# Performer's weights, constants and first moments made while the four-bit stage drains

## The edit

The tensors that the preparing block filled, and Performer's two output buffers, are allocated ahead of the four-bit stage and share no memory with it. The work of the preparing block and the first batch's moments and root are called in steps 21 and 22 of the four-bit pipeline. The preparing block is gone. In the Performer block the normalising of the first batch comes first and the two memsets behind it; GpSimd's root of the next batch moves from the beginning of a batch's loop body to the end of the one before.

```diff
+        last, first = slice((B - 1) * TB, B * TB), slice(0, TB)
+        first_moments, first_var_eps = Moments(core, "f_first", TB), sbuf("f_first_var_eps", [P, TB])
 
         def bank_of(n):
...
 
+            def first_roots():
+                pool.wait_ge(first_var_ready, 1)
+                pool.tensor_tensor(core.rstd[:, first], first_var_eps[:, :], core.minus_half[:, :], ALU.pow).then_inc(first_rstd_ready, 1)
+                ready.constants(pool)
+
...
+            pool.wait_ge(first_rstd_ready, 1)
 
         @block.vector
...
 
+            def first_statistics():
+                step = Tally(dve, first_step, first_moments.steps)
+                dve.wait_ge(x_updated, TB // G)
+                first_moments.take(dve, step, [x[:, j, :] for j in range(TB)])
+                first_moments.combine(dve, step, first_var_eps[:, :], EPS, mean=core.mean[:, first]).then_inc(first_var_ready, 1)
+                step.close()
+
             pipeline(dve, N, [(8, add_down), (4, split_n), (7, split_h(0)), (3, round_n), (6, round_h), (5, multiply(0)),
                               (7, split_h(1)), (2, scales_n), (5, multiply(1)), (5, scales_h)], SLOTS,
-                     fill={5: [(4, split_n), (3, round_n), (5, lambda t, s: last_statistics()), (5, multiply(0)), (2, scales_n),
+                     fill={N + 5: [(8, add_down), (7, split_h(0)), (7, lambda t, s: ready.split_proj(dve)), (6, round_h), (7, split_h(1))],
+                           N + 6: [(8, add_down), (7, split_h(0)), (7, lambda t, s: ready.low(dve, 0, 1, 2)), (7, split_h(1))],
+                           5: [(4, split_n), (3, round_n), (5, lambda t, s: last_statistics()), (5, multiply(0)), (2, scales_n),
                                (5, multiply(1)), (5, scales_h)],
                            6: [(4, split_n), (3, round_n), (5, multiply(0)), (6, round_h), (2, scales_n), (5, multiply(1)), (5, scales_h)]},
-                     between={2: low_weights(0, 1, 2, 3), 3: low_weights(4, 5, 6, 7), 5: low_weights(*range(WIDE_FILLS, FILLS))})
+                     between={2: low_weights(0, 1, 2, 3), 3: low_weights(4, 5, 6, 7), 5: low_weights(*range(WIDE_FILLS, FILLS)),
+                              N + 5: first_statistics, N + 6: lambda: ready.low(dve, 3)})
+            dve.wait_ge(first_var_ready, 1)
+            dve.wait_ge(ready.w_lo, len(ready.weights))
+            dve.wait_ge(ready.proj_step, 3)
 
         @block.scalar
...
-                              5: high_weights(*range(WIDE_FILLS, FILLS)), 9: lambda: act.wait_ge(last_rstd_ready, 2)})
+                              5: high_weights(*range(WIDE_FILLS, FILLS)), 9: lambda: act.wait_ge(last_rstd_ready, 2),
+                              N + 5: lambda: ready.high(act)})
 
         @block.tensor
...
+class PerformerReady:
+
+    def __init__(self, core, raw, ctx):
+        self.core, self.raw = core, raw
...
+        self.w = {n: pair(f"p_w{n}", [P, KD, D]) for n in "kvq"}
+        self.attn = [self.kept(f"p_attn{s}", [P, 2, D]) for s in range(2)]
+        self.wo = self.kept_pair("p_wo", [P, KD, D])
+        self.proj = pair("p_proj", [P, HC * M])
+        self.square_sum = sbuf("p_square_sum", [P, KD, HEADS])
+        self.keps = sbuf("p_keps", [P, P])
+        self.ones = sbuf("p_ones", [HEADS, P])
+        self.weights = (self.w["k"], self.w["v"], self.w["q"], self.wo)
+        core.ctx = outer
...
+    def constants(self, pool):
+        keps, ones, square_sum, made = self.keps, self.ones, self.square_sum, self.made
+        pool.memset(keps[:, :], KEPS).then_inc(made, 1)
+        pool.memset(ones[:, :], 1.0).then_inc(made, 1)
+
+        pool.memset(square_sum[:, :, :], 0.0).then_inc(made, 1)
+        pool.wait_ge(made, 3)
+        for c in range(KD):
+            pool.memset(square_sum[:, c, c * HC:(c + 1) * HC], 0.5 * DH ** -0.5).then_inc(made, 1)
+        pool.wait_ge(made, 3 + KD)
+        for c in range(KD):
+            part_c = square_sum[:, c, c * HC:(c + 1) * HC]
+            pool.affine_select(out=part_c, in_=part_c, compare_op=ALU.is_ge, fill=0.0, base=0,
+                               pattern=[[-DH, HC]], channel_multiplier=1).then_inc(made, 1)
+            pool.wait_ge(made, 4 + KD + 2 * c)
+            pool.affine_select(out=part_c, in_=part_c, compare_op=ALU.is_ge, fill=0.0, base=DH - 1,
+                               pattern=[[DH, HC]], channel_multiplier=-1).then_inc(made, 1)
+        pool.wait_ge(made, 3 + 3 * KD)
+
+    def split_proj(self, dve):
+        step, raw = Tally(dve, self.proj_step), self.raw
+        dve.wait_ge(raw.loaded, 16 * raw.LOADS)
+
+        step.add(dve.tensor_scalar(raw.proj[:, :], raw.proj[:, :], DH ** -0.25, None, ALU.mult))
+        step.wait()
+        split(dve, part(self.proj, slice(None)), raw.proj[:, :], step)
+
+    def low(self, dve, *ks):
+        for k in ks:
+            to = self.weights[k]
+            dve.wait_ge(self.w_hi, k + 1)
+            dve.tensor_tensor(to[1][:, :, :], self.raw.w[:, k], to[0][:, :, :].bitcast(F32), ALU.subtract).then_inc(self.w_lo, 1)
+
+    def high(self, act):
+        act.wait_ge(self.raw.loaded, 16 * self.raw.LOADS)
+        for k, to in enumerate(self.weights):
+            act.activation(to[0][:, :, :], self.raw.w[:, k], ACT.Copy).then_inc(self.w_hi, 1)
...
-        with ExitStack() as prep:
-            made, w_hi, w_lo, proj_step = (core.sem(f"p_{e}") for e in ("made", "w_hi", "w_lo", "proj_step"))
-            block = prep.enter_context(nc.Block())
-
-            @block.gpsimd
-            def _(pool):
-                pool.memset(keps[:, :], KEPS).then_inc(made, 1)
...
-            with pool.Fori(0, B) as b:
-                pool.wait_ge(var_ready, b + 1)
-                pool.tensor_tensor(rstd[:, bass.ds(b * TB, TB)], var_eps[:, :], core.minus_half[:, :],
-                                   ALU.pow).then_inc(rstd_ready, 1)
+            def batch(b):
                 pool.wait_ge(v_ready, b * 4 + 4)
...
                                        ALU.subtract).then_inc(k_shifted, 1)
+
+            with pool.Fori(0, B - 1) as b:
+                batch(b)
+                pool.wait_ge(var_ready, b + 1)
+                pool.tensor_tensor(rstd[:, bass.ds(b * TB + TB, TB)], var_eps[:, :], core.minus_half[:, :],
+                                   ALU.pow).then_inc(rstd_ready, 1)
+            batch(B - 1)
             mlp_layer.gpsimd(pool)
 
...
                 if tiles[0] == 0:
-                    ln.turn(b)
+                    ln.turn(b - 1)
                 for j in tiles:
                     ln.add(dve.bn_stats(moments.stats[:, j, :], x[:, bass.ds(b * TB + j, 1), :]))
...
             def normalise(b, tiles, wait_turned):
-                dve.wait_ge(rstd_ready, b + 1)
+                wait_count(dve, rstd_ready, b)
                 if wait_turned:
                     dve.wait_ge(n_turned, 4 * b)
...
                                     [:, :, r * VW:(r + 1) * VW]).then_inc(ctx_copied, 1)
 
+            normalise(0, range(TB), False)
             dve.memset(v[:, :, :, DH:VW], 1.0).then_inc(ones_set, 1)
             dve.memset(ctx_pair[:, :, :], 0.0).then_inc(ones_set, 1)
             dve.wait_ge(ones_set, 2)
-            statistics(0, range(TB))
-            combine(0)
-            normalise(0, range(TB), False)
             run(tail, merged, mlp_layer.Vector(mlp_layer, dve))(dve)
 
         @block.scalar
```

More of the change, by code:

```diff
@@ L807, in pipeline, with fp4_layer @@
     Pipeline(eng, turns, [phases], unroll, between, fill).run()
-def fp4_layer(core, dram, weights, performer_raw):
+def fp4_layer(core, dram, weights, performer_raw, ready):
     nc = core.nc
@@ L858, in fp4_layer @@
         last_moments, last_var_eps = Moments(core, "f_last", TB), sbuf("f_last_var_eps", [P, TB])
-        last = slice((B - 1) * TB, B * TB)
+        last, first = slice((B - 1) * TB, B * TB), slice(0, TB)
+        first_moments, first_var_eps = Moments(core, "f_first", TB), sbuf("f_first_var_eps", [P, TB])
         def bank_of(n):
@@ L877, in fp4_layer @@
         down_done, x_updated = sem("f_down_done"), sem("f_x_updated")
-        performer_raw.name_sems(core)
+        ready.name_sems()
+        first_step, first_var_ready, first_rstd_ready = sem("f_first_step"), sem("f_first_var_ready"), sem("f_first_rstd_ready")
         block = ctx.enter_context(nc.Block())
@@ L917, in _ @@
             pipeline(pool, N, [(6, divide_h), (6, restore_h), (3, restore_n), (2, divide_n)], SLOTS,
-                     between={7: clear_raw, 8: last_roots})
+                     between={7: clear_raw, 8: last_roots, N + 5: first_roots})
+            pool.wait_ge(first_rstd_ready, 1)
         @block.vector
@@ L1174, in load, with pair, kept, kept_pair @@
             sync.dma_start(self.proj[h * DH:(h + 1) * DH, h * M:(h + 1) * M], dram["p_projT"]).then_inc(self.loaded, 16)
-def performer_layer(core, dram, attn_dram, out_dram, raw, mlp_raw):
+class PerformerReady:
+    def __init__(self, core, raw, ctx):
+        self.core, self.raw = core, raw
```

(37 more changed lines are left out.)

## What the kernel has to compute

```python
x = x + _L0_attn_ref(_layernorm(x), Wq, Wk, Wv)
x = x + _L0_ffn_ref(_layernorm(x), w_gate, w_up, w_down)     # four-bit quantised inputs and weights
x = x + _L1_attn_ref(_layernorm(x), ...)                     # Performer attention, layer norm, MLP
x = x + _L1_ffn_ref(_layernorm(x), ...)                      # dequantised MLP

# of _L1_attn_ref, for 16 heads of 16:
q, k, v = split(video @ Wq.T + bq), split(video @ Wk.T + bk), split(video @ Wv.T + bv)
qp, kp = softmax_kernel(q, proj, True), softmax_kernel(k, proj, False)   # exp of features, 64 per head
out = (qp @ (kp^T @ v)) / (qp @ sum(kp))
attn = out @ Wo.T + bo
```

## The kernel as it stood

| | before |
|---|---|
| median of 3 runs | 2474.6 us (2470.22 to 2474.79) |
| the profiled execution | 2467.79 us |
| its span in the trace | 2466.0 us |
| mean granted TensorE clock | 0.976 of full |
| busy: TensorE, VectorE, ScalarE, GpSimd | 95%, 72%, 52%, 28% |

### Its profile

The page is one execution under the profiler, slowest core; times in us unless marked ns, Lnnn a source line. Parts: engine busy times, 40 slices in busy tenths (PEclk is TensorE's granted clock), DMA queues, the critical chain, the costliest instruction groups (busy, mean ns, idle before and its releaser), DMA issues.

```text
span 2466.0 us, 43761 instructions
## 1 busy us (share of the span) xinstructions
PE 2354.4 (95%) x16024; PEld 2179.2 (88%) x16024; DVE 1782.3 (72%) x3323; ACT 1293.4 (52%) x2027; POOL 702.0 (28%) x468
## 2 busy tenths in 40 slices
PE   7999997999999969999999999998999999999999
PEld 6999996999999958898898898987988998899998
DVE  5776777999999857557467566555887877877774
ACT  4445444444444326456456455455666665666554
POOL 1110112555444422312213123033334442311110
PEclk9999998999999989999999999987999999999999
DMA  5000000000000000000000000011000010000001
GB/s 185 0 0 0 0 1 20 1 0 0 0 0 1 1 18 1 18 9 9 17 9 9 17 9 9 17 48 48 18 26 17 17 51 29 9 24 20 26 26 35
DMA packets 43258, 45.68 MB, mean 19 GB/s; under 512 B 3120, under 2 KB 41904, under 8 KB 43184
## 3 DMA queue, kind: packets, MB, share of 16 engines
q1 hardware_dynamic: 43184, 44.69, 5.5%
HBM read 27.90 MB, written 16.78 MB: 18 GB/s over the span
## 4 chain that ended last, share of the span: by engine, by line
PE 53%; DVE 5%; issue 3%; ACT 2%; POOL 1%; DVEq 0%; ACTq 0%; POOLq 0%
PE m_ps_z L1891 13%; PE p_ps_a L1673 5%; PE p_ps_feat L279 4%; PE p_ps_a L1730 4%; PE p_ps_feat L281 3%; PE p_ps_feat L280 3%; PE m_ps_wide L279 3%; PE m_ps_wide L281 3%; PE m_ps_wide L280 3%; PE p_ps_a L1611 2%; PE p_ps_turn L1717 2%; PE m_ps_wide L1869 1%; PE m_ps_n L1852 1%; PE m_ps_wide L1870 1%; PE m_ps_z L1897 1%
## 5 line engine op out<-in xcount | busy, mean ns | idle before, releaser
L1983 DVE TENSOR_TENSOR m_a_lo<-m_a,m_a_hi 128x512 fp32r<-128x512 f32 x256 | 202.1, 806 | 144.1 <-ACT m_a_hi L1943 140.4
L1891 PE MATMUL m_ps_z<-m_w_hi,m_a_hi 128*128 128x256 f32 x1024 | 290.7, 284 | 1.6 <-DVE m_a_lo L1983 0.9
L1891 PE MATMUL m_ps_z<-m_w_hi,m_a_lo 128*128 128x256 f32 x1024 | 288.0, 281 | 0.0
L1891 PEld LDWEIGHTS m_ps_z<-m_w_hi,m_a_hi 128*128 128x128 f32 x1024 | 192.3, 188 | 13.6 <-DVE d_w_lo L2500 1.9
L1891 PEld LDWEIGHTS m_ps_z<-m_w_hi,m_a_lo 128*128 128x128 f32 x1024 | 192.7, 188 | 0.0
L1939 ACT ACTIVATE m_a<-m_ps_wide,d_b,d_w_gain 128x512 f32<-128x512 f32 x128 | 100.0, 781 | 135.5 <-PE m_ps_wide L281 131.4
L1356 POOL TENSOR_TENSOR p_kf<-p_kf,p_k_shift 128x1024 f32<-128x1024 f32 x64 | 119.5, 1905 | 155.4 <-DVE p_k_shift L1491 155.4
L1891 PE MATMUL m_ps_z<-d_w_lo,m_a_hi 128*128 128x256 f32 x512 | 144.7, 283 | 0.0
L1891 PE MATMUL m_ps_z<-m_w_lo,m_a_hi 128*128 128x256 f32 x512 | 143.6, 280 | 0.0
L1673 PE MATMUL p_ps_a<-p_ctx_pair,p_kf 128*128 128x34 f32 x1024 | 130.0, 285 | 0.0
L1673 PEld LDWEIGHTS p_ps_a<-p_ctx_pair,p_kf 128*128 128x128 f32 x1024 | 129.5, 205 | 0.4
(11 more groups left out here) (371 smaller groups left out, 8106.2 us busy)
## 6 DMA issues: line engine op xcount, KB each, us to landing
residual<-in_x SPq DMA_DIRECT2D x8, 1024.0 KB, 11.8
attn<-p_attn SPq DMA_DIRECT2D x32, 256.0 KB, 2.1
m_attn<-attn SPq DMA_DIRECT2D x16, 512.0 KB, 3.8
out<-residual SPq DMA_DIRECT2D x16, 512.0 KB, 2.9
raw_weights<-in_d_q SPq DMA_DIRECT2D x2, 1024.0 KB, 7.1
m_attn<-in_d_scale SPq DMA_DIRECT2D x3, 512.0 KB, 4.3
raw_weights<-in_m_w1T SPq DMA_DIRECT2D x1, 1024.0 KB, 4.8
raw_weights<-in_m_w2T SPq DMA_DIRECT2D x1, 1024.0 KB, 7.9
```

The lines of the kernel that those rows point to most:

```text
L1891: mm = pe.matmul(z, a, w[:, f, :], start=(f == 0 and k == 0 and j % 2 == 0), stop=(f == FC - 1 and k == 2), skip_group_check=True)
L1983: dve.tensor_tensor(self.a2[1][:, f, :], self.a[f % RING][:, :], self.a2[0][:, f, :].bitcast(F32), ALU.subtract).then_inc(self.a_lo, 1)
```

## Forecast, written ahead of the run

TensorE, idle 13.40 us at the border while Performer's first transposes wait for VectorE, was taken as the bound. The terms 8.5 - 0.2 + 0.5 gave about 9 us less: 2465.5 us, range 2459 to 2470.5.

## Timing with the edit

About level: a run takes 0.46% less time than it did.

| | before | after |
|---|---|---|
| median of 17 runs, taken side by side | 2470.31 us | 2456.98 us (2451.04 to 2461.66) |
| ratio, 95% interval | | 0.9954 (0.9943 to 0.9966) |
| the profiled execution, its span | 2467.79, 2466.0 us | 2456.98, 2455.3 us |
| mean granted TensorE clock | 0.976 | 0.98 |

The ratio means 11.4 us of 2470 (8.4 to 14.1).

A forecast was written before the change was run, and what follows sets the result against it.

The forecast's parts named there:

- normalising starts 10.3 us sooner: Border from four-bit stage to Performer: normalising starts near 886.7 instead of 897.02, 10.3 us sooner.
- 1.8 us of it is given back: Performer's start: memsets behind all eight normalisings make TensorE start 3.3 us after normalising begins, where it was 1.53.
- the transposes start 8.5 us sooner: Border: Performer's first transposes on TensorE start near 890.0 instead of 898.55, 8.5 us sooner.
- the drain pays 0.2: End of the four-bit stage: added low parts delay the split at 881.73 by perhaps 0.2 us.
- the clock returns 0.5: TensorE's restart in Performer: about the same slow beginning, up to 1 us to gain, 0.5 in the sum.
- the entry: Start of Performer's block: normalising begins about 0.8 us after the last residual add, from a 0.78 us gap before.
- the statistics 0.6 us past: Drain: statistics, near 3.7 us with combination, end about 0.6 us after the add of 876.77 could start, off TensorE's path.
- the low parts 0.2 us past a split: Drain: three low parts, some 1.9 us, fill the 1.88 before the split at 881.73, delaying it perhaps 0.2.
- The warning case: Performer's dense front: earlier restart leaves the clock lower through 20 us, costing 20 us, ending at 2485; slower had chance 0.04.

The follow-up runs named there:

- the second measurement: The whole change measured again with no edit, against the kernel before: ratio 0.9944 (0.993 to 0.9958).

## Afterwards

### Why the forecast of faster was right and its time was wrong

**The main cause.** Between the last residual add of the four-bit stage and Performer's first transposes TensorE was idle for 13.40 us, and is idle for 4.29 us after the change: 9.1 us. What went out of it was work of VectorE and GpSimd that needed nothing of the four-bit stage's last results: splitting Performer's weights, and the moments and root of the first eight tiles. Alone, moving the moments cut the idle time to 8.96 us and gave a ratio of 0.9986; alone, moving the weights and constants cut it to 8.71 us and gave 0.9978. Putting about 9 us of other VectorE work into the border of the changed kernel brought the idle time back to 13.31 us and the ratio to 0.9995 (0.9987 to 1.0004), so the shorter border carries the gain, with at most 3.2 us left for anything else in the change.

**The sum.** The forecast was: normalising starts 10.3 us sooner, 1.8 us of it is given back because the memsets now stand behind all eight normalisings, the transposes start 8.5 us sooner, the drain pays 0.2 and the clock returns 0.5. Measured in relation to the last add: the transposes start 9.1 us sooner. The term that is off is the entry: normalising starts 0.33 us after the add's end, where the forecast put 0.8. It had read 0.78 from the entry of the block behind the preparing one, while the block behind the four-bit stage was entered in 0.33 us in the kernel before too (add's end 885.87, first split 886.20). Normalising and memsets take 3.22 us ahead of the first transpose (forecast 3.3). With the memsets moved ahead again the idle time fell to 3.20 us and the first projection came some 1.5 us sooner, so this give-back is real at that place; the total, 0.9967, did not show it.

**The drain.** The forecast put the statistics 0.6 us past the time at which an add of the drain could start, off TensorE's path, and the low parts 0.2 us past a split. In the first trace of the changed kernel, with a lower clock there, the add waited 0.23 us for TensorE; in the second it stood right behind the moments, about 0.4 us later than before. In both the split started as its high part came (at 880.44 and 880.80), so the 0.2 us was not paid. In the second trace the drain took 28.8 us, with the moments alone in it 28.6, with the weights alone 28.6, and 28.6 before. The first trace had 30.4, with the clock at 0.62 over the last down products: half speed from 879.6 to 883.0, about 1.7 us. The second trace has the same work there and not the length, so the work does not set it.

**The clock.** The forecast said that TensorE restarts at about the same time as the clock has fallen, and so gets little back. It restarted at 889.62, and the clock was at its lower level (1.2 GHz) from 889.9 to 896.7, which are 6.8 us of its new beginning; in a second trace of the changed kernel they were 5.7 us, and before the change 7.5 us (898.55 to 906.05). From the first transpose to the first stabiliser product it took 36.5 and 36.0 us in the two traces of the changed kernel, against 36.8 before: 0.3 to 0.8 us, as forecast. The warning case, in which the dense front stays at the lower level for 20 us, did not come.

**The step that failed** is the base to which the sum was applied: "2474.6 less 9". That was the median of three runs. Seventeen runs of the same kernel, these three among them, gave 2470.31; 27 later ones gave 2469.17 and 18 on another chip 2467.47. But for one at 2554.3 the seventeen lie in two groups, six at 2461.7 to 2464.2 and ten at 2470.0 to 2475.0, and the three known ones were all of the upper group, which was bad luck; what parts the groups is open. The forecast of 9.1 us is a ratio of 0.9963, inside the measured interval of 0.9943 to 0.9966, though outside that of the second measurement (0.993 to 0.9958). But 2456.98 us lies 8.5 us below 2465.5 and outside the range of 2459 to 2470.5. Of that, 4.3 us are the base, 2.3 us the gain (11.4 by the ratio against 9.1), and the last 1.9 us the difference between the medians' 13.3 us and the ratio's 11.4. Taken from 2470.31, the same sum gives 2461.2 us, and with the stated 6.5 us downwards the range reaches 2454.7 and holds the measured time. The prediction had seen that three runs of before spread over 4.6 us, and that the profiled execution took 2467.79, 6.8 us less than their median, and yet centred its range on that median.

**What stays open.** The changed kernel measured 0.9954 and then 0.9944, which is 11.4 and 13.8 us where the idle time fell by 9.1. The variant with the memsets ahead of the normalising measured 0.9967, 8.1 us, where the idle time fell by 10.2. So the totals miss the idle time on both sides, and whether 1 to 4 us beyond the border's 9.1 belong to the change or to the scatter between executions isn't settled. New places in memory alone gave 1.0002 (0.9991 to 1.0013), and the changed kernel with the border filled up leaves between -1.0 and 3.2 us.

### What to carry to other kernels

At a border between stages, take the idle time of the bounding engine and list what of the work in it depends on the last result before it; the rest fits into the holes of the drain, where its cost is read from the waits of each instruction that follows it. Then read what the first instruction behind the border really waits for, since a semaphore for a few memsets can hold it back longer than the data does. Forecast the difference, and let the range of an absolute time be as wide as the runs of the kernel before are.

### What the runs showed of the hardware

The same Performer stretch, with the same 4906 products in the record, took from 710.1 to 720.9 us in eight traces, whatever the change. Windows of the changed kernel, of the kernel with only the new places, and of that with only the moments moved, over that stretch:

```profile
926.10:1636.20 710.10, 695.76 (x4906) 632.16 (x4907) 436.95 (x752) 377.79 (x509) 168.59 (x120) 0.99 0.03 11
```

```profile
933.50:1648.90 715.40, 700.96 (x4906) 635.80 (x4907) 438.58 (x752) 377.31 (x509) 168.41 (x120) 0.98 0.03 10
```

```profile
930.10:1651.00 720.90, 704.38 (x4906) 638.52 (x4907) 441.21 (x751) 377.28 (x509) 168.41 (x120) 0.97 0.03 10
```

The granted clock goes 0.99, 0.98, 0.97 with the length. Added up over windows of 2 us, the clock was at its lower level for 20.5, 30.7 and 37.6 us of the three stretches. Less half of that time, they are 699.8, 700.1 and 702.1 us long, and all eight traces come to 699.5 to 702.1 so: the time at the lower level makes most of the 10.8 us. The changed kernel's own two traces differ in this way too, 710.1 us with 20.5 at the lower level and 714.6 with 27.3. The spread is as large as the gain, and one trace of each kernel can't carry a difference of a few us in this stage. The Trainium skill, "TensorE: Matmul & The Clock Gate", section "What's actually happening", says that the number of slow products at the start of one and the same kernel differs from run to run; the two traces of the changed kernel show such a difference in the middle of a kernel too.

VectorE and GpSimd held each other up. In the drain after the change the scaling of the projection took 1.38 us instead of 0.44 while GpSimd multiplied from 863.89 to 866.48. VectorE and GpSimd of the kernel after:

```profile
865.39 1.38 DVE L1253 TENSOR_SCALAR raw_weights<-raw_weights 128x512 f32<-128x512 f32 x1
```

```profile
863.89 2.59 POOL L188 TENSOR_TENSOR f_h_q<-f_h_q,f_h_inv 128x1408 f32<-128x1408 f32 x1 [4.30 <-DVEq L962]
...
877.97 0.19 POOL L1242 TENSOR_SCALAR_AFFINE_SELECT p_square_sum<-p_square_sum 128x8 f32<-128x8 f32 x1
...
878.63 0.58 POOL L1245 TENSOR_SCALAR_AFFINE_SELECT p_square_sum<-p_square_sum 128x8 f32<-128x8 f32 x1
```

A select took 0.19 us beside VectorE's split that reads PSUM (from 877.61), and 0.58 us beside the low part that reads two operands of SBUF (878.48 to 879.16). The Trainium skill, "SBUF — State Buffer", section "Who interferes with whom", says that a VectorE instruction with two SBUF inputs contends with a GpSimd instruction that reads SBUF, that one in a two-port mode, which `tensor_scalar` can enter, contends with GpSimd too, and that whoever issues first shuts the other out for the whole instruction; both rows agree with it. Here it cost nothing. The kernel before had a hole of 2.46 us ahead of the four-bit stage's rounding, and it took the delay of the scaling: after the change the rounding started at 867.93, as its input from ScalarE ended at 867.90.

```profile
869.57 1.62 DVE L199 SCALAR_TENSOR_TENSOR f_h_q<-f_h_magic,f_h_q 128x1408 f32<-128x1408 f32 x1 [2.46 <-ACT f_h_magic L194]
```
